# Absolute-sum and out_proj jobs spaced around the weight slab loads of a fused Mamba-2 and ternary FFN layer

### Which function is being tuned?

```python
proj = layernorm(x) @ in_proj_w                  # 2048 -> 10304: gate, hBC, dt
hBC  = silu(conv4(hBC));  hs, B, C = split(hBC)  # 64 heads of 64, 8 groups, state 128
dt   = softplus(dt + dt_bias);  A = -exp(A_log)
y    = chunked_state_space(hs * dt, A * dt, B, C) + D * hs
yf   = y * silu(gate)
x    = x + (norm_w * yf * rsqrt(mean(yf**2) + 1e-6)) @ out_proj_w
# FFN: w = clip(round(W / s), -1, 1) * s,  s = mean(|W|) + 1e-8, for W_up, W_gate, W_down
h    = layernorm(x)
x    = x + (silu(h @ up.T) * (h @ gate.T)) @ down.T
```

### Which lines change?

The jobs get new halves. `job_half` gives each half of a macro a place or none: none before half 2, from half 64 on, and in both halves of every macro that loads weight slabs (m % 4 == 3, except the last). The other 48 halves take four ScalarE jobs each and eight VectorE jobs per three halves. ScalarE's jobs have two pairs of buffers, for the sums and for wo, and `close_job` issues the next load one job later; the C-decay buffer is given up for a wo buffer (`Chbuf` writes over `eac`, and the load of eac waits for y). The memsets of hsdt and Spad move ahead of the first stage, and those of xc shrink to the edges. The first weight slabs wait for 11 and 14 normalised tiles in place of 8 and 13. SyncE loads y of the first out_proj tile and four wo_b slabs before the barrier, at scan step 123; slabs share semaphores in pairs. x1 pieces and their semaphores go from four to six.

```diff
--- before.py
+++ after.py
@@ -181,11 +181,12 @@
         self.s_first = s("first_const_landed")
         self.s_const = s("const_landed")
 
-        self.s_jl = [s(f"job_landed{i}") for i in range(3)]
+        self.s_jl = [s("abs_job_landed0"), s("abs_job_landed1")]
+        self.s_jw = [s("wo_job_landed0"), s("wo_job_landed1")]
         self.s_job = s("job_done")
         self.s_vl = s("vector_job_landed")
         self.s_vjob = s("vector_job_done")
-        self.s_wow = s("wo_written")
+        self.s_wow = [s("wo_written0"), s("wo_written1")]
         self.s_jd = [s(f"down_job_landed{i}") for i in range(4)]
         self.s_djob = s("down_job_done")
         self.s_red = s("sums_reduced")
@@ -235,7 +236,7 @@
         self.s_sadd = s("state_added")
         self.s_scast = s("state_cast")
 
-        self.s_wo = [s(f"wo_slab_landed{i}") for i in range(32)]
+        self.s_wo = [s(f"wo_slabs_landed{i}") for i in range(16)]
         self.s_yn = [s("yn_landed0"), s("yn_landed1")]
         self.s_xr = [s("residual_landed0"), s("residual_landed1")]
         self.s_omm = s("out_unit_done")
@@ -260,9 +261,9 @@
         self.s_usil = s("up_silu_done")
         self.s_h = s("hidden_done")
         self.s_dmm2 = s("down_bank_done")
-        self.s_x1r = [s(f"x1_landed{i}") for i in range(4)]
+        self.s_x1r = [s(f"x1_landed{i}") for i in range(6)]
         self.s_dnev = s("down_evicted")
-        self.s_ow = [s(f"out_written{i}") for i in range(4)]
+        self.s_ow = [s(f"out_written{i}") for i in range(6)]
         self.s_gram = s("y_squares_done")
         self.s_gex = s("y_squares_taken")
         self.s_rms = s("rms_step")
@@ -310,6 +311,9 @@
                         ).then_inc(self.s_x[tt % 4], 16)
 
     def dve_ln1(self, e):
+        for i in range(2):
+            e.memset(self.hsdt(i), 0.0)
+            e.memset(self.Spad(i), 0.0).then_inc(self.s_clr, 1)
         for tt in range(18):
             if tt < 16:
                 st = self.st1(tt)
@@ -421,7 +425,8 @@
         return self.at(157, q, 1024)
 
     def Chbuf(self, q):
-        return self.at(161, q, 1024)
+
+        return self.eac(q)
 
     def eac(self, q):
         return self.at(165, q, 1024)
@@ -676,11 +681,9 @@
 
 
     def dve_fused(self, e):
-        for i in range(2):
-            e.memset(self.hsdt(i), 0.0)
-            e.memset(self.Spad(i), 0.0).then_inc(self.s_clr, 1)
         for v in range(6):
-            e.memset(self.xc(v), 0.0).then_inc(self.s_clr, 1)
+            e.memset(self.xc(v)[:, 0:3], 0.0)
+            e.memset(self.xc(v)[:, 515:517], 0.0).then_inc(self.s_clr, 1)
         self.dve_dt(e)
         last = None
         for m in range(34):
@@ -695,8 +698,7 @@
                     self.dve_m(e, steps[0])
                 if m < 32:
                     self.dve_conv(e, v)
-                if 0 in steps:
-                    self.dve_job(e, steps[0])
+                self.dve_jobs(e, 2 * m + hf, 0)
                 if 1 in steps:
                     self.dve_tr(e, steps[1])
                     self.dve_ch(e, steps[1])
@@ -707,10 +709,10 @@
                     self.dve_conv(e, v + 1)
                     if v == 0:
                         self.dve_dt_split(e)
-                if 1 in steps:
-                    self.dve_job(e, steps[1])
+                self.dve_jobs(e, 2 * m + hf, 1)
                 if m < 32:
                     self.dve_conv(e, v + 2)
+                self.dve_jobs(e, 2 * m + hf, 2)
                 last = steps.get(1)
 
     def conv_width(self, v):
@@ -798,59 +800,64 @@
         for m in range(34):
             for hf in range(2):
                 steps, ahead = dict(self.steps_of(m, hf)), dict(self.steps_of(m, hf + 1))
-                v, n, job = 6 * m + 3 * hf, 10 * m + 5 * hf, 3 * (2 * m + hf) - 3
+                v, n, job = 6 * m + 3 * hf, 10 * m + 5 * hf, self.first_job(2 * m + hf)
                 if m < 32:
                     self.act_evict(e, v, n)
                 if last is not None:
                     self.act_state(e, last)
+                if job is not None:
+                    self.act_job(e, job)
                 if m < 32:
-                    if job >= 0:
-                        self.act_job(e, job)
                     self.act_gate(e, n + 1)
                     self.act_silu(e, v)
                     self.act_evict(e, v + 1, n + 2)
-                    if 0 < job:
-                        self.load_job(e, job + 2)
-                    if job >= 0:
-                        self.load_job(e, job + 3)
                 if 0 in ahead:
                     self.act_exp(e, ahead[0])
                 if 0 in steps:
                     self.act_state(e, steps[0])
+                if job is not None:
+                    self.act_job(e, job + 1)
+                if m + hf == 0:
+                    self.act_dt_tables(e)
                 if m < 32:
-                    if job >= 0:
-                        self.act_job(e, job + 1)
-                    else:
-                        self.act_dt_tables(e)
                     self.act_evict(e, v + 2, n + 3)
-                    self.load_job(e, job + 4)
                 if 1 in ahead:
                     self.act_exp(e, ahead[1])
+                if job is not None:
+                    self.act_job(e, job + 2)
                 if m < 32:
-                    if job >= 0:
-                        self.act_job(e, job + 2)
                     self.act_gate(e, n + 4)
-                    if job >= 0:
-                        self.store_wo(e, job + 2)
-                    else:
-                        self.load_job(e, 2)
                     self.act_silu(e, v + 1)
+                if job is not None:
+                    self.act_job(e, job + 3)
+                if m < 32:
                     self.act_silu(e, v + 2)
-                elif m == 32 and hf == 0:
-                    self.load_job(e, job + 2)
-                    for i in range(3):
-                        self.act_job(e, job + i)
-                    self.store_wo(e, job + 2)
+                if 2 * m + hf == 1:
+                    for i in range(2):
+                        self.load_abs(e, i)
+                        self.load_wo_half(e, i)
                 last = steps.get(1)
-        e.wait_ge(self.s_wow, 16 * 64)
-
-
-
-    def job_buf(self, i):
-        return self.vf((104, 196, 200)[i % 3], 1024)
-
-    def job_out(self, i):
-        return self.vb((104, 196, 200)[i % 3], 1024)
+        self.close_job(e, 192)
+        for i in range(2):
+            e.wait_ge(self.s_wow[i], 16 * 32)
+
+
+
+
+    def job_half(self, hh):
+
+        rest = hh < 2 or hh >= 64 or (hh // 2 % 4 == 3 and hh < 62)
+        return None if rest else hh - 2 - (0 if hh >= 62 else 2 * (hh // 8)) - (14 if hh >= 62 else 0)
+
+    def first_job(self, hh):
+        p = self.job_half(hh)
+        return None if p is None else 4 * p
+
+    def abs_buf(self, a):
+        return self.vf((104, 196)[a % 2], 1024)
+
+    def wo_buf(self, w):
+        return self.vf((161, 200)[w % 2], 1024)
 
     def wo_half(self, dram, w):
         return dram[w // 2 * 128:w // 2 * 128 + 128, w % 2 * 1024:w % 2 * 1024 + 1024]
@@ -859,32 +866,50 @@
         o = 128 * (t % 2) + t // 2 * 2 + half
         return self.sums[:, o:o + 1]
 
-    def load_job(self, e, i):
-
-        n, k = divmod(i, 3)
-        if n >= 64:
-            return
-        if k == 2 and n:
-            e.wait_ge(self.s_wow, 16 * n)
-        elif n:
-            e.wait_ge(self.s_job, i - 2)
-        src = self.wo_half(self.wo, n) if k == 2 else self.wtile(2 * n + k)[:, 0:1024]
-        e.dma_start(out=self.job_buf(i), in_=src).then_inc(self.s_jl[k], 16)
+    def load_abs(self, e, a):
+        e.dma_start(out=self.abs_buf(a), in_=self.wtile(a)[:, 0:1024]).then_inc(self.s_jl[a % 2], 16)
+
+    def load_wo_half(self, e, w):
+        e.dma_start(out=self.wo_buf(w), in_=self.wo_half(self.wo, w)).then_inc(self.s_jw[w % 2], 16)
+
+    def close_job(self, e, i):
+
+
+        n, k = divmod(i - 1, 3)
+        if k == 2:
+            e.wait_ge(self.s_job, i)
+            e.dma_start(out=self.wo_half(self.wo_b, n), in_=self.wo_buf(n).bitcast(BF16)[:, 0:1024]
+                        ).then_inc(self.s_wow[n % 2], 16)
+        elif 2 * n + k + 2 < 128:
+            e.wait_ge(self.s_job, i)
+            self.load_abs(e, 2 * n + k + 2)
+        if i % 3 == 2 and 3 <= i and i // 3 + 1 < 64:
+            e.wait_ge(self.s_wow[(i // 3 - 1) % 2], 16 * ((i // 3 - 1) // 2 + 1))
+            self.load_wo_half(e, i // 3 + 1)
 
     def act_job(self, e, i):
         n, k = divmod(i, 3)
-        e.wait_ge(self.s_jl[k], 16 * (n + 1))
+        if i:
+            self.close_job(e, i)
         if k < 2:
-            e.activation(self.job_out(i), self.job_buf(i), AF.Abs,
-                         accum_out=self.sum_col(2 * n + k, 0)).then_inc(self.s_job, 1)
+            a = 2 * n + k
+            e.wait_ge(self.s_jl[a % 2], 16 * (a // 2 + 1))
```

(92 more changed lines are left out.)

### What does the profiler show before the change?

How to read it: one execution, slowest core, us unless ns; L and a number is a source line. 1 busy time by engine, 2 the same in 40 slices (tenths; PEclk the granted TensorE clock), 3 DMA queues, 4 the chain that set the end, 5 groups by cost and what they waited for, 6 DMA issues and landing times.

```text
span 4956.9 us, 66386 instructions; the slowest of 8 cores (4908.0 to 4956.9 us)
## 1 busy us (share of the span) xinstructions
PE 4644.1 (94%) x23985; PEld 2221.4 (45%) x24284; DVE 2263.1 (46%) x2700; ACT 1389.1 (28%) x1996; POOL 634.0 (13%) x684
## 2 busy tenths in 40 slices
PE   5988989989899699999999999988899999999999
PEld 3444445445445345544444444433344444444444
DVE  6666877768678522236666666544410000000000
ACT  6656666666666334421000000000000000000000
POOL 1223333223333200000000000000000000000000
PEclk8999999999999899999999999999999999999999
DMA  8677686786787699857777777777632222222333
GB/s 210 153 167 179 179 187 175 184 184 166 188 185 174 201 302 302 279 188 230 229 229 229 229 227 229 260 226 227 222 111 77 77 77 77 77 77 77 111 117 113
DMA packets 252641, 883.90 MB, mean 178 GB/s; under 512 B 35280, under 2 KB 55824, under 8 KB 219424
## 3 DMA queue, kind: packets, MB, share of 16 engines
q1 hardware_dynamic: 130368, 476.11, 34.2%
q10 hardware_dynamic: 78480, 234.43, 15.7%
q0 software_dynamic: 43472, 169.09, 11.7%
HBM read 747.14 MB, written 174.59 MB: 186 GB/s over the span
## 4 chain that ended last, share of the span: by engine, by line
PE 80%; DMA 11%; DVE 4%; issue 2%; ACT 2%; ACTq 1%; SPq 0%; POOLq 0%; DVEq 0%
PE pb L1405 35%; PE pb L609 16%; PE pb L1424 15%; PE pb L1122 8%; DMA out<-arena 2%; DMA arena<-eac_s 2%; DMA arena<-dec_s 2%; DMA arena<-wg 1%; DVE arena L737 1%; PE pb L641 1%; ACTq L1235 1%; DMA arena<-x 1%; DMA arena<-wu 1%; PE pb L663 1%; PE pb L645 1%
## 5 line engine op out<-in xcount | busy, mean ns | idle before, releaser
L1405 PE MATMUL pb<-arena 128*128 128x512 bf16 x8128 | 1754.9, 379 | 2.0 <-DVE arena L1441 2.0
L1405 PEld LDWEIGHTS pb<-arena 128*128 128x128 bf16 x8128 | 795.3, 98 | 961.0 <-issue 2.5
L609 PE MATMUL pb<-arena 128*128 128x512 bf16 x5052 | 1160.0, 381 | 14.6 <-ACT arena L930 9.5
L1424 PE MATMUL pb<-arena 128*128 128x512 bf16 x4014 | 899.0, 384 | 52.1 <-DVE arena L1453 29.7
L609 PEld LDWEIGHTS pb<-arena 128*128 128x128 bf16 x5120 | 498.5, 98 | 586.1 <-issue 26.3
L1492 ACT ACTIVATE arena<-pb,c_scal 128x1024 bf16<-128x1024 f32 x128 | 142.4, 1113 | 2113.1 <-PE pb L1405 1571.3
L1441 DVE TENSOR_TENSOR arena<-arena,pb 128x1024 bf16<-128x1024 bf16 x128 | 156.2, 1221 | 1124.8 <-PE pb L1405 1108.1
L1424 PEld LDWEIGHTS pb<-arena 128*128 128x128 bf16 x4096 | 403.4, 99 | 547.7 <-issue 77.3
L737 DVE SCALAR_TENSOR_TENSOR arena<-arena,c_convw 128x512 f32<-128x512 bf16 (+2 forms) x576 | 504.8, 876 | 74.3 <-ACT arena L908 33.9
L1122 PE MATMUL pb<-arena 128*128 128x512 bf16 x1992 | 472.3, 380 | 29.5 <-DMA arena<-wo_b 18.8
L1337 DVE SCALAR_TENSOR_TENSOR arena<-arena,c_scal 128x2048 bf16<-128x2048 f32 x192 | 451.5, 2352 | 20.8 <-DVE arena L1334 0.9
(11 more groups left out here) (126 smaller groups left out, 3027.9 us busy)
## 6 DMA issues: line engine op xcount, KB each, us to landing
tern_s<-arena POOLq DMA_DIRECT2D x192, 512.0 KB, 8.2
arena<-tern_s SPq DMA_DIRECT2D x192, 512.0 KB, 4.0
arena<-wd ACTq DMA_DIRECT2D x128, 512.0 KB, 8.7
arena<-wu SPq DMA_DIRECT2D x64, 1024.0 KB, 5.8
arena<-wg SPq DMA_DIRECT2D x64, 1024.0 KB, 8.3
arena<-wd SPq DMA_DIRECT2D x64, 1024.0 KB, 7.6
arena<-wps POOLq DMA_DIRECT2D x80, 512.0 KB, 14.3
arena<-wu SPq DMA_DIRECT2D x65, 512.0 KB, 5.6
```

Source lines behind the costliest of these rows:

```text
L609: mm = e.matmul(self.pb[n % 3], w[:, k * 128:(k + 1) * 128], self.xlnT()[:, k, tb * 512:(tb + 1) * 512], start=(k == 0), stop=(k == 15))
L1405: mm = e.matmul(self.pb[b + 2 * part + blk], self.ring(t)[:, k * 128:(k + 1) * 128], self.xT()[:, 4 * blk:4 * blk + 4, k, :], start=(k == ...
L1424: mm = e.matmul(self.pb[tt], self.h(8 * g8 + es)[:, tt * 128:(tt + 1) * 128], self.ring(2 * m + es // 4)[:, (es % 4) * 512:(es % 4 + 1) * ...
```

### How fast was the old version?

| what | value |
|---|---|
| time, median of 3 runs | 4960.58 us (4958.9 to 4966.19) |
| the profiled execution's own time, and its span | 4958.47 us, 4956.9 us |
| spans of the eight cores | 4908.0 to 4956.9 us |
| TensorE matmul busy | 4644.1 us, 94% |
| VectorE, ScalarE, GpSimd busy | 2263.1, 1389.1, 634.0 us |
| DMA moved, mean rate | 883.90 MB, 178 GB/s |
| software queue q0 (GpSimd's slab loads and ternary stores) | 169.09 MB, 11.7% of 16 engines' span |
| TensorE, first ynT_s load of out_proj waited for | 6.0 us, once |
| VectorE L1453 waits for x1 pieces, 4500 us to the end | 48.4 us in 16 waits, longest 5.0 us |
| TensorE waits of any kind, 4200 us to the end | none |

### What did the forecast say?

The prediction took the kernel to be bound by TensorE. It summed stalls 100, denser jobs -5, start 8, stage end 20 and x1 pieces 7 to 130 us saved, so 4831 us, range 4790 to 4885.

### Did it help?

The edit saved 1.3% of the run time.

| | before | after |
|---|---|---|
| time, median | 4960.58 us | 4905.13 us |
| ratio to the kernel before, 95% interval | | 0.9869, 0.985 to 0.9888 |
| the profiled execution's own time, span | 4958.47, 4956.9 us | 4905.13, 4903.6 us |
| spans of the eight cores | 4908.0 to 4956.9 us | 4868.0 to 4903.6 us |
| TensorE matmul busy, share of the span | 94% | 95% |

Some executions of every kernel here are longer by a lower clock on one die, so the ratio and the times given for the experiments are those of undisturbed executions, which for the changed kernel took 4892.6 to 4905.1 us. It is faster by 55 us by the medians of the table and by 65 us by the ratio; 130 us were forecast, and the time lies above the range. The experiments ran on two chips, on which the kernel before took 4986 to 5004 us.

A forecast was written before the change was run, and what follows sets the result against it.

The forecast's parts named there:

- denser jobs: Fused stage, other macros: a third more jobs, 2 us more VectorE work on 41.11 busy, costing 5 us in small waits.
- removing the stalls of the macros that reload weight slabs: Fused stage, seven macros: taking out all job loads ends the wait for decay rows, recovering 100 of 117 us.
- DMA load: Slab-reloading macros: ten 1 MB slabs still fill about 34 of 45 us, so 85% of 117 us is recovered.
- Strongest way to the other side: Fused stage: slab loads alone keep DMA full, 117 us stay; denser jobs cost 48 us against 35 gained: 4974 us.
- The start: Kernel start: 6 us off from memsets on the chain, 2 us from x alone on the DMA engines.
- The barrier and early loads: Fused stage's end: the wo wait goes, barrier and wo_b waits shrink as y and four slabs are there: 20 us.
- The x1 pieces: FFN's down projection and tail: two more pieces shorten first-half evictions and the tail by 7 us.

### Why was the prediction wrong: it priced denser jobs by VectorE's busy time, not by the loop through their single buffer?

**The main cause.** The prediction took 100 us from removing the stalls of the macros that reload weight slabs, and 5 us back for denser jobs elsewhere. The fused stage, start included, got only about 14 us shorter where 103 were forecast. The stalls did go: TensorE's waits for decay rows fell from 91.1 to 10.6 us, and a stretch with slab loads rose from 30.99 to about 45 busy of 48 us.

The price of the denser jobs was mis-sized: the 5 us were 65 to 75. The prediction counted 2 us more of VectorE's busy time per macro and saw room, since VectorE was busy 41.11 of 48 us. But VectorE's jobs have one buffer: reduce, release, issue, land, reduce. In the chain of waits the loads took 6.3 and 8.3 us from the end of one reduction to the start of the next, so a turn took 7.5 to 9.5 us, and the change put the third job of a half only one convolution (2.6 us) behind the second. VectorE then stands at its queue's head with scan work behind it: 176.4 us in all against 59.1 before, of which 171.3 us lie before the 32 third jobs, 5.4 us each, and about 5 before the other 96. TensorE gets its transposes, products and exponents late: 105.9 us of small waits against 13.3, and 44 to 46 busy of 48 us in macros that had 47.74.

Two experiments show the wait for the landing as the cause. With the reductions, all loads and ScalarE's denser jobs kept, and only the wait for the landing gone, the last slab matmul started at 1552.2 us instead of 1646.2 and the kernel took 4850 to 4856 us, about 77 us under the changed kernel by the ratios to the kernel before. With VectorE's jobs put back to one per scan step in every macro, it took 4851 and 4858 us beside 4916 to 4937 us for the changed kernel on the same chip, and the last slab matmul came 70 us earlier.

Even so, with that price gone, the fused stage was about 80 us shorter than before (last slab matmul at 1560 us against 1641, medians of the cores, on two chips), not 103. The other 20 or so lie in the recovery of the stalls and in the start.

**DMA load.** The prediction multiplied one stretch's loss of 16.75 us by seven macros, 117 us; all stretches of 48 us from 264 to 1512 us together lacked 111 against one with 47.74 busy, so this size was right. It said that slab loads alone would nearly fill the DMA engines in those macros, so that 85% would be recovered. With VectorE's jobs as before and ScalarE's resting, the wait for decay rows was 22.4 us against 91.1 (60 to 91 over the eight cores before), 75% less, with the DMA share at 0.90. What the prediction named as the block, VectorE's job loads in SyncE's stream, could stay there once ScalarE's loads rested: the block lasts as long as a load takes to land. That step named the right queue and left out the loads that made it slow. What resting VectorE's jobs alone would have given was not run.

**Strongest way to the other side.** It had the denser macros 2 us longer each, 48 in all. Their price was larger, 3 to 4 us per macro, but the stalls had gone too, and so it did not become slower.

**The start, 8 us.** TensorE was 63 weight loads ahead at 170 us, 18 us. Only a third came with memsets and later slabs. The rest probably goes with the first halves having no jobs, where ScalarE had waited 16.9 us for its first; this was not tested alone. With memsets, later slabs and six pieces alone the kernel gained 40 us (24 to 56), which the pieces explain by themselves, so these runs show no gain of those two start parts at the end.

**The barrier and early loads, 20 us.** From the last slab matmul to the first of the FFN it took 556.7 us before and 555.3 after. Waits for wo_b fell from 18.8 to 6.0 us, but 10.9 us for y of the second tile (6.0 for the first one before) and a barrier piece of 9.17 us (8.92 before) stand there, and the barrier itself did not come sooner after the last slab matmul (first load of a wo_b slab behind it 44.5 us after that matmul's start, 42.9 before). Behind it the DMA share is 1.0 for 40 us at 324 to 363 GB/s in both kernels: out_proj's first pass runs at the pace at which its slabs arrive, and from the first of those loads to the FFN it took 513.6 us before and 508.8 after in the slowest cores, 5 us less. The step took waits that overlap one transfer-bound stretch as if each could be saved. The Trainium skill ("SBUF — State Buffer", The DMA setup-cost knee) gives about 330 to 340 GB/s for a transfer of 1 MiB; the slabs here are of 0.5 MB and many are under way at once, so the 324 to 363 of this trace are near that rate, but no run here has one such transfer by itself.

**The x1 pieces, 7 us.** They were the best part of the change. The FFN's matmuls took 35 us less and the tail 6 us less. Six pieces in the kernel before cut the waits for evictions from 29.7 to 1.4 us; four pieces put back into the kernel after brought 20.8 us of them back and cost 30 to 36 us. The prediction saw that TensorE does not wait for evictions in the second half, and then gave the first half only a few us. All 29.7 us of the wait lay there, between 3100 and 3600 us, and in the same stretch VectorE waited 75.1 us for pieces. The granted clock was lower there too: in stretches of 40 us it went down to 0.81 before, and after to 0.91. On the experiment's chip the pieces account for 24 of the 35 us in the matmuls; whether the rest is the chip's or another part's is open, but pieces and start alone on the kernel before bring the FFN to 2697 us, 32 of the 35.

This term was too small by about 35 us and the barrier's too large by about 19, while the fused stage's sum was too large by about 90. So the 55 us measured are nearer to the forecast than its main step deserves: that is luck.

**Left open.** In the turns of the chain shown, the load starts 0.1 us after the reduction ends, so the turn is the landing; how much SyncE's other work in the same stream adds over the whole stage was not separated. The plainest remedy that the trace suggests, the third job of a half at a place with more work ahead of it, was not run, and neither was a second buffer for VectorE's jobs.

### What carries over to other kernels?

Work "in the gaps" has two prices: its instruction time, and the turn of its buffer. Before you pack it more densely, look at the distance between each job and the one ahead of it, and compare the shortest with reduce, release, issue and landing together: here the jobs with 8 us from the job ahead hardly waited, and the one with a convolution of 2.6 us between waited 5.4 us each time. An engine that is 85% busy has little slack for standing in line. A wait of an engine off the critical path is harmless only until work that the critical engine needs stands behind it in the same queue. When a change bundles several parts, add up each part's stretch in both traces: here two parts of opposite sign met in one stage, and a part thought minor gave most of the result.

### What did the runs show of the hardware?

The 0.5 MB job loads of VectorE landed in a median of 4.7 to 5.4 us between 600 and 1500 us in the changed kernel, and 5.6 to 7.8 us before, where ScalarE's job loads also ran beside the slab loads. The slab loads themselves went from a median of 13.1 to 10.2 us there. The granted clock in the stretch with a stall was 0.82 before: it held 171 weight loads against 288 in the stretch ahead of it, work of about 19.5 us by that stretch's pace, while TensorE idled 17.0 us, so the stall cost more than its idle time. The many waits of 1 to 3 us in the changed kernel went mostly with a clock of 1.00, in stretches where TensorE was busy 44.6 of 48 us.
